# k's rope half ahead of q's, and blank rows written by SyncE, in an attention and experts kernel

## What was changed

The rope's four products are taken by k and q and not by table: `kr` (both products of k) comes first, `qr` (both of q) a slot later. The sum, the high part and the low part are each made in two halves, k's a slot ahead of q's: sum in slots 3 and 4, high in slots 4 and 5, low in slots 5 (ahead of that slot's maximum) and 6 (behind the normalisation). SyncE sends k's three parts, then the two high parts of q and the zeros, then the four spreads, then the low part of q. The blank rows are no longer sent by GpSimd: VectorE copies the row ends of the eight experts into a table of integers, and SyncE reads each into a register and writes 128 rows from there on, for the first group in the last attention step, for the second ahead of its load of row tile 40. The table of row numbers and its constants go.

```diff
 
 SORT_AT = {2: (0, 0), 3: (0, 1), 5: (0, 2), 6: (0, 3), 9: (1, 0), 11: (1, 1)}
 SORT_LATER_AT = {0: (1, 2), 2: (1, 3)}
-PAD_AT = {1: 0, 4: 1, 7: 2, 8: 3, 10: 4}
-PAD_LATER_AT = {1: 5, 3: 6, 4: 7}
+PADS_FROM = 40
 
 SORT_BY_TILE = {6: (6, 0, 0), 7: (6, 0, 1), 9: (6, 0, 2), 10: (6, 0, 3), 12: (6, 1, 0), 13: (6, 1, 1), 15: (6, 1, 2), 16: (6, 1, 3),
                 29: (7, 0, 0), 30: (7, 0, 1), 32: (7, 0, 2), 33: (7, 0, 3), 35: (7, 1, 0), 36: (7, 1, 1), 38: (7, 1, 2), 39: (7, 1, 3)}
-PAD_BY_TILE = {27: 0, 28: 1, 40: 2, 41: 3, 43: 4, 44: 5, 46: 6, 47: 7}
+
 
 PV_AT = {0: (0, -1), 3: (1, -1), 6: (2, -1), 9: (3, -1)}
 HEADS_OUT_AT = {1: (0, -1), 4: (1, -1), 7: (2, -1), 10: (3, -1)}
...
             for dst, src in ((wo_s[:], wo), (bo_s[:], bo.broadcast_to([P, D])), (router_s[:], router)):
                 sp.dma_start(dst, src).then_inc(S["loaded_o"], 16)
 
+            def pad(group):
+
+                sp.wait_ge(S["pads_ready"], group + 1)
+                for e in range(EXPERTS):
+                    at = sp.value_load(pad_rows[:, group, e:e + 1], min_val=0, max_val=(SORTED_TILES - 1) * P)
+                    sp.dma_start(sorted_dram[bass.ds(at, P), :], blank_s[:].bitcast(F32)).then_inc(padded_sem[group], 16)
+
             def emit(s):
 
                 if s.has(3):
...
                 def stack_k():
 
                     if s.has(1):
-                        s.wait(sp, S["low_done"], 1, 1, 1)
+                        s.wait(sp, S["low_done"], 1, 2, 1)
                         s.wait(sp, S["k_spread"], 0, SPREAD, SPREAD)
                         for n, part in enumerate((high, low, high)):
                             sp.dma_start(way(k_stack, n), part[:, 1, :].bitcast(F32)).then_inc(S["k_stacked"], 16)
 
-                def stack_q():
+                def stack_q_high():
 
                     if s.has(1):
+                        s.wait(sp, S["high_done"], 1, 2, 2)
                         s.wait(sp, S["score_mm"], -1, UNITS, UNITS)
                         q = q_stack[(s.t + 1) % 2]
-                        for n, part in enumerate((high, high, low)):
-                            sp.dma_start(way(q, n), part[:, 0, :].bitcast(F32)).then_inc(S["stacked"], 16)
+                        for n in range(2):
+                            sp.dma_start(way(q, n), high[:, 0, :].bitcast(F32)).then_inc(S["stacked"], 16)
                         sp.dma_start(shift_rows_of(q), zero_row[:].bitcast(F32).rearrange("p (o t) -> p o t", o=1).broadcast_to([8, GROUPS, T])
                                      ).then_inc(S["stacked"], 16)
+
+                def stack_q_low():
+
+                    if s.has(1):
+                        s.wait(sp, S["low_done"], 1, 2, 2)
+                        sp.dma_start(way(q_stack[(s.t + 1) % 2], 2), low[:, 0, :].bitcast(F32)).then_inc(S["stacked"], 16)
 
                 def spread_k():
 
...
                             sp.dma_start(k_diag[(s.t + 1) % 2][at, :, w, :].bitcast(F32), k_stack[at].bitcast(F32)).then_inc(S["k_spread"], 16)
 
                 stack_k()
-                stack_q()
+                stack_q_high()
                 spread_k()
+                stack_q_low()
+                if s.t == B - 1:
+                    pad(0)
 
                 if s.t == 1:
                     for dst, src in ((route_s[:], route.broadcast_to([P, ROUTE_LEN])), (places_s[:], places),
...
             sp.wait_ge(S["padded_a"], 16 * EXPERTS)
             sp.wait_ge(S["sorted_a"], 16 * 2 * GROUP_TILES[0])
             for m in range(ALL_ROW_TILES):
+                if m == PADS_FROM:
+                    pad(1)
                 if m == ROW_FROM[1]:
                     sp.wait_ge(S["listed"], 2)
                     sp.wait_ge(S["padded_b"], 16 * EXPERTS)
...
                     sorted_dram, bass.IndirectOffsetOnAxis(ap=slots[:, n, k:k + 1], axis=0),
                     rows[:, FOUR * (p % 2) + n, :], None).then_inc(signal, 16)
 
-            def pad(group, e):
-
-                if e == 0:
-                    pool.wait_ge(S["pads_ready"], group + 1)
-                nc.gpsimd.indirect_dma_start(
-                    sorted_dram, bass.IndirectOffsetOnAxis(ap=pad_slots[:, group, e:e + 1], axis=0),
-                    blank_s[:].bitcast(F32), None).then_inc(padded_sem[group], 16)
-
             def sort_by_tile(m):
 
                 if m in SORT_BY_TILE:
...
                         nc.gpsimd.affine_select(four, four, [[0, 4], [1, P]], ALU.is_ge, 0.0, base=0,
                                                 channel_multiplier=-1).then_inc(S["causal_done"], 1)
 
-                def rope_sum():
+                def rope_sum(c, name):
 
                     if s.has(1):
-                        s.wait(pool, S["rot_turned"], 1, 2, 2)
-                        s.wait(pool, S["low_done"], 0, 1, 1)
-                        nc.gpsimd.tensor_tensor(roped[:], turned_a[:], turned_b[:], ALU.add).then_inc(S["roped_done"], 1)
+                        at = slice(c * T, (c + 1) * T)
+                        s.wait(pool, S[f"{name}_turned"], 1, 2, 2)
+                        s.wait(pool, S["low_done"], 0, 2, 2 - c)
+                        nc.gpsimd.tensor_tensor(roped[:, at], turned_a[:, at], turned_b[:, at], ALU.add).then_inc(S["roped_done"], 1)
 
                 wide = [P, TILES, D]
                 for n in range(UNITS):
                     if n in SELECT_AT:
                         keep_causal(*SELECT_AT[n])
+                    if n == 3:
+                        rope_sum(1, "kr")
                     if n == 4:
-                        rope_sum()
+                        rope_sum(0, "qr")
                     if n == 8 and s.has(-1):
                         if s.t == 1:
                             pool.wait_ge(S["loaded_o"], 48)
...
                 nc.scalar.activation(gap_exp[:], gap[:], ACT.Exp).then_inc(S["gap_exp_done"], 1)
 
             def emit(s):
-                def high_part():
-
-                    s.wait(act_e, S["roped_done"], 1, 1, 1)
-                    s.wait(act_e, S["stacked"], 0, STACKED, STACKED)
-                    s.wait(act_e, S["k_stacked"], 0, 48, 48)
-                    nc.scalar.activation(high[:].rearrange("p c t -> p (c t)"), roped[:], ACT.Copy).then_inc(S["high_done"], 1)
+                def high_part(c):
+
+                    s.wait(act_e, S["roped_done"], 1, 2, 2 - c)
+                    if c == 1:
+                        s.wait(act_e, S["k_stacked"], 0, 48, 48)
+                    else:
+                        s.wait(act_e, S["stacked"], 0, STACKED, STACKED)
+                    nc.scalar.activation(high[:, c, :], roped[:, c * T:(c + 1) * T], ACT.Copy).then_inc(S["high_done"], 1)
 
                 def exp(u, d):
                     g, c = divmod(u, 3)
...
             def find_pads(group):
 
                 dve.wait_ge(S["based"], sum(GROUP_PAIRS[0:group + 1]))
-                nc.vector.tensor_scalar(pad_slots[:, group], base[:], row_of[:, 0:1], None, ALU.add).then_inc(S["pads_ready"], 1)
+                nc.vector.tensor_copy(pad_rows[:, group], base[0:1]).then_inc(S["pads_ready"], 1)
 
             def list_step(group, n):
 
...
                 op.then_inc(S["list_step"], 1)
 
             def emit(s):
-                def turn_with(name, dst, at, sem_name):
+                def turn_with(name, c):
 
                     bank = misc[BANK[name]]
                     s.wait(dve, S[f"{name}_mm"], 1, 1, 1)
-                    s.wait(dve, S["roped_done"], 0, 1, 1)
+                    s.wait(dve, S["roped_done"], 0, 2, 2 - c)
                     if s.t == -1:
                         dve.wait_ge(S["tables_done"], 2)
-                    for n in range(2):
+                    for n, dst in enumerate((turned_a, turned_b)):
                         nc.vector.scalar_tensor_tensor(
-                            out=dst[:, n * T:(n + 1) * T], in0=bank[:, n * T:(n + 1) * T], scalar=bias_t[:, at + n:at + n + 1],
-                            in1=rope_t[:, at // 2, :], op0=ALU.add, op1=ALU.mult).then_inc(S[sem_name], 1)
-
-                def low_part():
-
-                    s.wait(dve, S["high_done"], 1, 1, 1)
-                    nc.vector.tensor_tensor(low[:].rearrange("p c t -> p (c t)"), roped[:],
-                                            high[:].bitcast(F32).rearrange("p c t -> p (c t)"), ALU.subtract).then_inc(S["low_done"], 1)
+                            out=dst[:, c * T:(c + 1) * T], in0=bank[:, n * T:(n + 1) * T], scalar=bias_t[:, 2 * n + c:2 * n + c + 1],
+                            in1=rope_t[:, n, :], op0=ALU.add, op1=ALU.mult).then_inc(S[f"{name}_turned"], 1)
+
+                def low_part(c):
+
+                    s.wait(dve, S["high_done"], 1, 2, 2 - c)
+                    nc.vector.tensor_tensor(low[:, c, :], roped[:, c * T:(c + 1) * T],
+                                            high[:, c, :].bitcast(F32), ALU.subtract).then_inc(S["low_done"], 1)
 
                 def values():
 
...
```

(37 more changed lines are left out.)

## What the kernel has to compute

```python
mod = (_silu(L0_c) @ L0_wmod).reshape(L0_c.shape[0], 6, 1, -1)
sa, ca, ga, sb, cb, gb = (mod[:, 0], ..., mod[:, 5])
ga = (2 * (ga >= 0) - 1) * jnp.maximum(jnp.abs(ga), 0.25)      # gb likewise
h = _layernorm(x, axis=-1) * (1 + ca) + sa
x = x + ga * attention(h)
h = _layernorm(x, axis=-1) * (1 + cb) + sb
x = x + gb * experts(h)
# attention
q, k = _apply_rope(q, cos, sin), _apply_rope(k, cos, sin)
scores = jnp.einsum('bhqd,bhkd->bhqk', q, k) / jnp.sqrt(D_K)
attn = jax.nn.softmax(jnp.where(causal, scores, -jnp.inf), axis=-1)
out = jnp.einsum('bhqk,bhkd->bhqd', attn, v)  # then Wo and its bias
# experts: top 2 of 8, shares made to sum to 1
h = gelu_new(jnp.einsum('nc,ech->neh', xf, w_fc) + b_fc)
out = jnp.einsum('neh,ehc->nec', h, w_proj) + b_proj
y = jnp.einsum('nec,ne->nc', out, combine)
```

## Baseline

| | before |
|---|---|
| median of 3 runs | 640.96 us (637.25 to 641.5) |
| the profiled execution's own time | 638.77 us |
| its span | 637.0 us |
| TensorE busy (matmul) | 499.4 us, 78% |
| VectorE busy | 382.3 us, 60% |
| GpSimd busy | 366.4 us, 58% |
| ScalarE busy | 301.6 us, 47% |
| q1 transfers (SyncE and ScalarE) | 63408 packets, 50.08 MB, 29.0% of 16 engines |
| q0 transfers (GpSimd) | 5056 packets, 9.54 MB, 4.6% of 16 engines |

### Profiler output for the unedited kernel

One profiled execution on the slowest core, in us unless ns is written; L12 is line 12 of the kernel. 1 busy time (PEld: TensorE's weight loads), 2 busy tenths in 40 slices (PEclk: granted clock), 3 DMA queues, 4 the chain that ended last, 5 costly groups with the idle time before them and its releaser, 6 DMA issues.

```text
span 637.0 us, 13283 instructions
## 1 busy us (share of the span) xinstructions
PE 499.4 (78%) x3982; PEld 393.4 (62%) x3982; DVE 382.3 (60%) x1153; ACT 301.6 (47%) x862; POOL 366.4 (58%) x502
## 2 busy tenths in 40 slices
PE   0626878888878878968888878875999999979960
PEld 0414555566556556646656646553899999979950
DVE  3437547758758758768768667863254564425642
ACT  0003335444445435445345345432678888848740
POOL 8102225435476475585486385586267877765762
PEclk9859789988889988999989899985799999989995
DMA  4031242261461451451452452411222333226622
GB/s 122 11 93 60 65 137 65 63 189 58 112 176 58 115 178 40 132 159 55 137 155 71 116 135 65 112 55 43 53 59 67 85 79 78 70 69 179 190 62 95
DMA packets 70100, 61.51 MB, mean 97 GB/s; under 512 B 10329, under 2 KB 63197, under 8 KB 70032
## 3 DMA queue, kind: packets, MB, share of 16 engines
q1 hardware_dynamic: 63408, 50.08, 29.0%
q0 software_dynamic: 5056, 9.54, 4.6%
q10 hardware_dynamic: 1568, 1.05, 0.6%
HBM read 26.45 MB, written 13.04 MB: 62 GB/s over the span
## 4 chain that ended last, share of the span: by engine, by line
PE 47%; SPq 15%; DVE 13%; DMA 11%; issue 6%; POOL 5%; ACT 2%; POOLq 0%; DVEq 0%; ACTq 0%
PE ps_sc L1381 10%; DMA k_diags<-k_stack 7%; PE ps_max L1389 6%; PE ps_pv L1389 5%; PE misc L1555 5%; SPq L503 4%; SPq L515 4%; PE ps_pv L1511 4%; SPq L495 4%; DVE maxima L1208 3%; PE ps_max L1452 2%; PE ps_sc L1480 2%; DVE z L968 2%; PE ps_max L1459 2%; DVE low L1166 2%
## 5 line engine op out<-in xcount | busy, mean ns | idle before, releaser
L819 ACT ACTIVATE probs<-ps_sc 128x512 f32<-128x512 f32 x192 | 114.2, 596 | 201.7 <-PE ps_sc L1480 156.3
L1208 DVE TENSOR_REDUCE maxima<-ps_max 128x2 f32<-128x512 f32 (+1 forms) x192 | 130.9, 684 | 108.9 <-PE ps_max L1461 54.7
L688 POOL TENSOR_SCALAR_AFFINE_SELECT probs<-probs 128x512 f32<-128x512 f32 x128 | 83.1, 654 | 56.1 <-ACT probs L819 54.8
L675 POOL DMA_INDIRECT results<-after_k,row_in x78 | 77.8, 998 | 50.7 <-DVE after_k L982 34.9
L785 ACT ACTIVATE after_k<-ps_sc,after_k 128x128 f32<-128x128 f32 x312 | 98.5, 374 | 0.3 <-PE ps_sc L1381 0.3
L1381 PE MATMUL ps_sc<-x_in,after_k 128*128 128x128 f32 x624 | 85.7, 282 | 0.8 <-ACT x_in L791 0.8
L1381 PEld LDWEIGHTS ps_sc<-x_in,after_k 128*128 128x128 f32 x624 | 78.4, 197 | 1.7 <-ACT x_in L791 1.5
L625 POOL DMA_INDIRECT sorted_rows<-rows,slots x64 | 65.4, 1021 | 14.7 <-issue 8.6
L1480 PE MATMUL ps_sc<-q_stacks,k_diags 128*128 128x256 f32 x256 | 67.4, 348 | 1.3 <-DMA q_stacks<-shift_t 1.3
L1511 PE MATMUL ps_pv<-probs,v_wides 128*32 128x256 f32 (+1 forms) x1024 | 60.7, 359 | 6.0 <-POOL probs L688 6.0
L1452 PE MATMUL ps_max<-k_diags,q_stacks 128*128 128x512 f32 x64 | 30.9, 483 | 36.4 <-DMA k_diags<-k_stack 35.4
(11 more groups left out here) (159 smaller groups left out, 958.3 us busy)
## 6 DMA issues: line engine op xcount, KB each, us to landing
k_diags<-k_stack SPq DMA_DIRECT2D x64, 128.0 KB, 2.6
gate_now<-gate_rows SPq DMA_DIRECT2D x16, 320.0 KB, 4.3
row_in<-sorted_rows SPq DMA_DIRECT2D x78, 65.0 KB, 1.9
k_stack<-high SPq DMA_DIRECT2D x32, 128.0 KB, 2.1
q_stacks<-high SPq DMA_DIRECT2D x32, 128.0 KB
x_in<-in_x SPq DMA_DIRECT2D x16, 128.0 KB, 3.4
k_stack<-low SPq DMA_DIRECT2D x16, 128.0 KB, 2.1
q_stacks<-low SPq DMA_DIRECT2D x16, 128.0 KB
```

What stands on the lines that cost most here:

```text
L675: nc.gpsimd.indirect_dma_start(result_dram, bass.IndirectOffsetOnAxis(ap=row_in[m % RING][:, D + 1:D + 2].bitcast(U32), axis=0), y_out[m % ...
L688: nc.gpsimd.affine_select(four, four, [[0, 4], [1, P]], ALU.is_ge, 0.0, base=0, channel_multiplier=-1).then_inc(S["causal_done"], 1)
L819: nc.scalar.activation(probs[:, g % 2, c], ps_sc[u % 2][:], ACT.Exp, scale=SCALE).then_inc(S["exp_done"], 1)
L1208: nc.vector.tensor_reduce(to, of, AX, ALU.max).then_inc(S["max_done"], 1)
```

## Forecast, written ahead of the run

The prediction took attention steps to be bounded by a loop of TensorE, VectorE's low part, SyncE's sends and TensorE's wait for k's last spread. Sum: 641 - 26 - 5 - 2 = 608 us, 594 to 624 in 8 cases of 10.

## Timing with the edit

Run time went down by 4.5%.

Measured beside each other, the kernel before took 637.25 us (median of 10 runs) and the changed one 607.78 us (median of 10 runs, 601.08 to 614.8): a ratio of 0.9547, with a 95% interval of 0.9494 to 0.96. The predicted 608 us is met; the terms behind it were not, as the stages show. The times of the table come from one traced execution of each kernel; they are starts of instructions in the traces (the last line is the span).

The account below looks back on a forecast made before the run.

Parts of the forecast that it names:

- predicted 26 us: Attention steps: TensorE's shorter wait for the last spread of k gives 2 us in 13 steps, 26 us.
- 2 us of a 2.5 us wait: Each attention step: TensorE waits 35.4 us in 14 places, 2.5 us each; 2 us counted as gained.
- ten transfers up to the spreads: SyncE's queue: three k issues, three of q's and four spreads stay ten, so the spread lands about 2.5 us earlier.
- a delay of VectorE at slot 5: Slower case: VectorE stalls at slot 5 for ScalarE's half; 0.7 us lost in 14 steps, about 651 us; slower 0.04.
- the early low part of k: VectorE, slot 5: low part before the maximum at half width, ending at 222.6, so k's issues begin 2.5 us earlier.
- predicted 7 us: Blank rows off GpSimd's queue: 5 us at the change to the experts and 2 us at the second group.
- the prediction had 5: Change to the experts: eight sends off GpSimd are 7.8 us; 5 us counted, since the last attention step must end too.
- for which it had 2: Second group's blank rows: SyncE waits 10.6 us for them; 2 us counted as gained.
- the ring of 12 row tiles: Second group: the ring mostly hides SyncE's 10.6 us wait for the blank rows, so only 2 us are gained.
- SyncE's queue has room: Blank rows: SyncE's own sixteen writes fit into its idle time.
- base of 641 us: Whole kernel: the time before the change from which the predicted gains were subtracted, 641 us.

## Review

### Why the total was right and its terms were not

**The cause of the 4.5%.** Two gains of about the same size add up. The rope in halves with its order of transfers alone took the kernel from 639.58 to 624.11 us (ratio 0.9788), the blank rows written by SyncE alone to 622.13 us (0.9746); the product is 0.954, the whole change measured 0.9547. The first shortens the attention steps: the stack of q's and k's parts, on which a step's first matmul waits, is complete earlier, and TensorE's wait for it goes from 35.4 to 8.0 us. The second takes sends off GpSimd's queue, which held the experts' row tiles back twice.

**Attention, predicted 26 us, measured 18.6 us.** The prediction took 2 us of a 2.5 us wait back in each of 13 steps. Two of its steps failed. The first is the size of the wait: 35.4 us in 14 places is not 2.5 us a step, as 8.2 of them stand ahead of the first step and 5.5 ahead of the second. The 14 repeated steps waited 21.7 us in 12 places, 1.6 us a step, so that 26 us were more than the whole wait there. The prediction also counted ten transfers up to the spreads (which lay k's part of the stack on the diagonal blocks); before the change there were eleven, with the row of zeros.

The second is the step from the wait to the time. In the repeated steps the wait for the stack did go, all of it, but a step gave 0.97 us: 14 steps took 337.6 us before (66.6 to 404.2) and 324.0 us after (61.6 to 385.6); the start to the second step gave the other 5.0 us. In these 14 steps three other waits of TensorE grew: for VectorE's shift rows by 10.4 us, for ScalarE's h_t by 5.5 us, for the transfers of the shift rows by 3.6 us. One shrank, that for VectorE's normalised z, by 8.2 us: the low part (what the rounded high part leaves over) had stood ahead of the normalisation, and q's half now stands behind it (in a kernel with k's half ahead of it again, this wait was 10.8 us, against 6.2 us in the changed kernel beside it). All in all TensorE was idle 10.2 us less and busy 3.4 us less. The prediction had none of these four waits in its sum; it named a delay of VectorE at slot 5 only as the way to a slower kernel.

A run shows the same. With k's low part put back behind slot 6, TensorE again waited 23.2 us for the stack, against 6.4 us in the changed kernel beside it, and the times were 609.29 and 609.82 us. With k's low part early TensorE waited 19.8 us for the shift rows, with it late 8.9 us, since the early low part stands ahead of slot 5's maximum, from which those rows are made.

**Which part of the rope does it.** The prediction laid the gain on the early low part of k. It did come earlier: k's transfers began 11.1 us into a step (median of 12 steps), against 14.1 us before. But that is not needed: with k's low part late and the new order of transfers, the kernel took 609.29 us. Nor is the new order: with q's low part sent ahead of the spreads as before, and k's low part early, it took 609.33 us, and the last of the stack went out 18.2 us into a step, as good as the 18.4 us of the new order (before the change, 21.0 us). Both of these kernels keep the halves, which alone bring k's transfers forward to 13.0 us when its low part is late. No run has the halves with the old order and a late low part, so what the halves give by themselves stays open.

**Clock.** A part of what is missing from the 26 us may be the clock. TensorE's granted clock falls for single stretches in both kernels, and a step without waits feels it more. Windows of one step each (us, busy us of PE, PEld, DVE, ACT and POOL, granted clock, share of the DMA engines, GB/s), the changed kernel first:

```profile
246.49:268.37 21.88, 19.02 (x164) 13.38 (x164) 17.64 (x51) 10.96 (x25) 17.17 (x28) 1.00 0.36 107
268.37:294.54 26.17, 23.19 (x170) 16.42 (x169) 18.80 (x63) 11.01 (x26) 14.27 (x22) 0.80 0.47 140
```

```profile
235.20:260.41 25.21, 23.08 (x167) 16.52 (x168) 18.07 (x63) 10.39 (x25) 12.21 (x19) 0.81 0.35 106
260.41:284.44 24.03, 18.94 (x162) 13.43 (x163) 17.09 (x50) 11.34 (x25) 19.04 (x29) 1.00 0.44 128
```

At a mean clock of 0.80 (a mixture of its levels of 1.2 and 2.4 GHz) a step of the changed kernel takes 4.3 us more than its neighbour at the full clock; before, 1.2 us more, as the wait for the stack was there to be filled: at the end of the slow step, at 260.41, there was none, at the end of its neighbour 2.7 us. Over the 14 steps the mean clock is much the same, 0.93 before and 0.94 after. But the eight steps of the changed kernel at the full clock take 22.3 us on average, where the three before at 0.98 to 1.00 took 23.8 us, and the six others take 24.3 us, where the other eleven before took 24.2 us: in these two traces the gain lies in the steps at the full clock. This is read from rows; no run changed the clock alone.

**Blank rows, predicted 7 us, measured 11.5 us in the whole change.** The change to the experts gave 6.5 us, for which the prediction had 5. The stretch behind it, with the second group, gave 5.0 us, for which it had 2: it held that the ring of 12 row tiles hides most of that wait. The ring hid less than half of it. SyncE waited 10.6 us for the second group's blank rows, and the 15 results of the experts around that wait (from the 40th to the 55th) took 35.6 us before, and 35.6 us with the rope alone changed; in every traced kernel in which SyncE writes the blank rows they took 29.5 to 29.6 us, 6.0 us less. GpSimd sends a blank tile where a fixed slot comes in its queue, and with results and blank tiles at about 1 us each it had fallen behind: it sent at 561.20 us a result made at 552.3 us. Its last blank send at 559.93 us released SyncE's load at 562.98 us, TensorE stood still for 3.73 us, and one result came 7.44 us after the one before. In the changed kernel and with the blank rows alone there is no such gap; with the rope alone it is 7.38 us.

At the first group, the wait of 19.0 us for GpSimd's blank rows became one of 10.6 us for its last sorted rows, so 8.4 us were to be had there. With the blank rows alone the kernel gained 8.3 us at the change to the experts and 7.6 us after it. In the traced execution of the changed kernel the first two results of the experts lie 6.4 us apart in a stretch at half the full clock, against 3.5 us there at the full clock, which is 2.9 us of the difference. A second traced execution of the changed kernel, without that stretch, gained 7.2 and 7.7 us in the two places, and 17.5 us in the attention.

**Why the sum came out.** By luck. That SyncE's queue has room held: its eight writes took 8.44 us beside the last attention step. The sum itself was 33 us; 30.1 us were gained between the two traced executions. An overestimate of 7.4 us in the attention met an underestimate of 4.5 us in the blank rows (8.5 and 7.9 us by the second execution), and the base of 641 us was higher than the 637.25 us measured beside the change, so that the time came out at 607.78 us for 608 by terms that were each off.

**What stays open.** What paces a step now, at 21.6 to 23.1 us with the full clock, is not settled by a run. In the stretch looked at, the chain of waits runs through ScalarE's heads, shift rows, its issue of a transfer and k's high part, and VectorE's maximum of slot 5. With three of the four spreads left out (which leaves three quarters of k's blocks zero) the traced execution gained 4.9 us by the second step and 0.5 us in each later one, at 593.17 us for the kernel; so the transfers' load may cost something still. The Trainium skill, "DMA: Bandwidth & Descriptors", section "Issuing engines are not separate DMA queues", says that transfers started by different engines run on the same 16 DMA engines and interleave. This case fits that: TensorE's wait for the shift rows' transfers, which ScalarE starts, fell from 4.9 to 1.1 us when SyncE's three spreads were left out.

### What to carry to other kernels

A total of waits over a window is not an amount for each step: look first where the longest ones stand. Removing a wait gains at most its length, and less where the engine's next wait comes up behind it: before counting it, list the engine's other waits in the same loop, and ask which of them the reordered work will lengthen. When several parts of a change work on the same wait, put each back alone before giving one of them the gain. A prefetch ring hides a late producer only for as long as the loads run ahead: look where in the producer's own queue the last item stands, not only how deep the ring is.

### What had not been expected of the hardware

SyncE's write of a blank tile at an address from a register takes about as long in a row as GpSimd's indirect send: eight in 8.44 us, 1.06 us each with the reading of the register, against 0.97 us for each of GpSimd's. The gain is that the time stands in a queue that has it to spare. And one and the same reordering can leave 17 us of waits more in TensorE's list (23.2 us against 6.4 us for the stack) at the same total time.
